# Four steps to a turn of the loop, with the next step's first products made at the end of a step

## The edit

The loop runs four turns of four steps; the four steps stand one behind the other in the program, and only the fourth ends in a turn of the loop. In the first three, the transposes of the next step's first features (into a buffer of their own, `F0`), its context keys and values and its queries are issued within the last steps of the convolution stage and just behind it, on all engines. In the last mix, the gates of the first sequence now stand ahead of the products with W_k, and those of both sequences follow each other. TensorE leaves out a wait for a semaphore value that the same program has already awaited. The context is loaded ahead of the band loads, the buffer KA lies elsewhere, and one table load of ScalarE and the clearing of V1 on GpSimd are moved.

```diff
+UNROLL = 4
+ROUNDS = ITERS // UNROLL
+class Step:
+    def __init__(self, rnd, s):
+        self.rnd, self.s = rnd, s
+    def __mul__(self, n):
+        return self.rnd * (UNROLL * n) + self.s * n
+    def __add__(self, n):
+        return Step(self.rnd, self.s + n)
...
-        KA = carve(o_cols, 0, [P, KD, NB * T])
+        KA = carve(h_cols, 2 * D, [P, KD, NB * T])
+        F0 = carve(qk_cols, 1024, [P, KD, NB, T])
...
 # TensorE
-            with pe.Fori(0, ITERS) as it:
-                turn, readers = [0] * len(RINGS), {}
+            with pe.Fori(0, ROUNDS) as rnd:
+                turn, readers, seen = [0] * len(RINGS), {}, {}
+                for s in range(UNROLL):
+                    it = step(rnd, s)
+                    def held(sem, at, n):
+                        if seen.get(sem, (-1, -1)) < (at.s, n):
+                            seen[sem] = (at.s, n)
+                            pe.wait_ge(sem, due(sem, at, n))
...
+                    def in_next(work, *args):
+                        nonlocal it
+                        it = step(rnd, s + 1)
+                        work(*args)
+                        it = step(rnd, s)
...
+                    def first_features(bb, ring):
+                        for m in range(KD):
+                            b = take(("fT", 0, m, bb), ((feat0_a, feat0_v)[m], bb), ring)
+                            for t in (2 * bb, 2 * bb + 1):
+                                if m == 0:
+                                    pe.wait_ge(x0_ready, due(x0_ready, it, t))
+                                last = tp(b[:, (t % 2) * P:(t % 2 + 1) * P], xn0[:, t, m * P:(m + 1) * P], ident[:])
+                            last.then_inc(full_of(("fT", 0, m, bb)), 1)
+                    def first_queries(m, ring):
+                        pe.wait_ge(feat0_a, due(feat0_a, it, NB - 1))
+                        pe.wait_ge(feat0_v, due(feat0_v, it, NB - 1))
+                        to_columns(("q1", m), (q1_ready, m), W["L0_xattn_Wq"], m, lambda k, bb: F0[:, k, bb, :], ring=ring)
+                    if s == 0:
+                        context_keys(0)
+                        for bb in range(NB):
+                            context_values(bb, 0)
+                        for bb in range(NB):
+                            first_features(bb, 0)
+                        for m in range(KD):
+                            first_queries(m, 0)
...
                     if u == H + 14:
                         to_features(8, xn, 0, ring=3)
+                        if s < UNROLL - 1:
+                            if u == len(CONV) - 5:
+                                in_next(first_features, 0, 2)
+                            if u == len(CONV) - 3:
+                                in_next(first_features, 1, 2)
+                            if u == len(CONV) - 2:
+                                in_next(context_keys, 2)
+                            if u == len(CONV) - 1:
+                                in_next(context_values, 0, 2)
+                            if u == len(CONV):
+                                in_next(context_values, 1, 3)
+                            if u == len(CONV) + 1:
+                                in_next(first_queries, 0, 0)
                 heads_to_tokens(1)
+                    if s < UNROLL - 1:
+                        in_next(first_queries, 1, 0)
                 to_features(7, xn, 1)
...
-                for bb in range(NB):
-                    if bb == 1:
-                        to_features(8, xn, 1)
+                    mixed_gates(0, 0)
+                    to_features(8, xn, 1)
+                    mixed_keys(0, 1)
+                    mixed_keys(1, 2)
+                    mixed_gates(1, 3)
...
+                    if s == UNROLL - 1:
                 pe.wait_ge(sg_ready, due(sg_ready, it, NT - 1))
                 pe.wait_ge(sg_part, due(sg_part, it, NT - 1))

 # ScalarE
+                    if s < UNROLL - 1:
+                        in_next(first_queries, 0)
                 mixed(0)
-                ahead(ACT.Sigmoid)
                 features(7, 1)
+                    if s < UNROLL - 1:
+                        in_next(first_queries, 1)
+                    ahead(ACT.Sigmoid)

 # VectorE
+                        if s < UNROLL - 1 and u in (len(CONV) - 4, len(CONV) - 2):
+                            in_next(first_features, (u - (len(CONV) - 4)) // 2)
+                    if s < UNROLL - 1:
+                        in_next(context_keys)
+                        in_next(context_values)
                 tokens_out(NB - 1)
...
                 features(7, 1)
-                mixed(0)
+                    mixed(0, 0)
                 add_conv(1)
                 moments(5, 1, halves_of(x))
                 normalised(5, 1, whole_of(x), xn)
+                    mixed(0, 1)
                 features(8, 1)
-                mixed(1)
+                    mixed(1, 0)
+                    mixed(1, 1)

 # GpSimd
+                    if s == 0:
                 pool.wait_ge(kv1_ready, due(kv1_ready, it, 0))
                 for t in range(NT):
+                        if s > 0:
+                            pool.wait_ge(xo_ready, due(xo_ready, Step(rnd, s - 1), t))
                     g.tensor_tensor(x[:, t, :], xin[:, t, :], W["L0_xattn_bo"][:], ALU.add).then_inc(xb_ready, 1)
```

More of the change, by code:

```diff
@@ L45 @@
 BR = 4
+MIXED = ((1, 0), (0, 1))
 DR = 3
@@ new lines, in _, with take, seq, to_features @@
+            with pe.Fori(0, ROUNDS) as rnd:
[6 more added lines that the diff above has]
+                            pe.wait_ge(sem, due(sem, at, n))
+                    def take(key, read, ring=0):
+                        b = RINGS[ring][turn[ring] % len(RINGS[ring])]
+                        turn[ring] += 1
+                        if b in readers:
+                            held(*readers[b])
+                        readers[b] = (read[0], it, read[1])
+                        place[now[0], key] = (b, fills[b])
+                        fills[b] += 1
+                        return bank[b]
+                    def seq(m, bb):
+                        return F[:, m, bb, 1:T + 1]
+                    def to_features(n, src, bb, ring=0):
+                        for m in range(KD):
+                            b = take(("fT", n, m, bb), ((feat_a, feat_v)[m], feat_at(n, bb)), ring)
+                            for t in (2 * bb, 2 * bb + 1):
+                                if m == 0:
+                                    pe.wait_ge(tok_ready, due(tok_ready, it, tok_at(n, t)))
+                                last = tp(b[:, (t % 2) * P:(t % 2 + 1) * P], src[:, t, m * P:(m + 1) * P], ident[:])
+                            last.then_inc(full_of(("fT", n, m, bb)), 1)
+                    def features_in(n, bb):
+                        held(feat_a, it, feat_at(n, bb))
+                        held(feat_v, it, feat_at(n, bb))
+                    def to_tokens(key, reader, w, n=D, shift=False, src=None, col=0, ring=0):
+                        t = key[-1]
+                        b = take(key, reader, ring)
+                        for k in range(KD):
+                            if src is None:
+                                lhs = F[:, k, t // 2, tile_cols(t, 1 if shift and k == 1 else 0)]
+                            else:
+                                lhs = src(k)[:, t * P:(t + 1) * P]
+                            last = mm(b[:, 0:n], lhs, w[:, k, col:col + n], start=k == 0, stop=k == KD - 1)
+                        last.then_inc(full_of(key), 1)
+                    def to_columns(key, reader, w, m, rhs, part=None, ring=0):
+                        if part in (None, 0):
+                            b = take(key, reader, ring)
+                        else:
+                            b = bank_of(key)
+                        for bb in range(NB) if part is None else (part,):
+                            for k in range(KD):
+                                last = mm(b[:, bb * T:(bb + 1) * T], w[:, k, m * P:(m + 1) * P], rhs(k, bb), start=k == 0, stop=k == KD - 1)
+                        if part != 0:
+                            last.then_inc(full_of(key), 1)
+                    def in_next(work, *args):
[3 more added lines that the diff above has]
+                        it = step(rnd, s)
+                    def context_keys(ring):
+                        pe.wait_ge(ctx_in, due(ctx_in, it, 0))
+                        b = take(("k1",), (kv1_ready, 0), ring)
@@ L687, in queries_keys @@
                         for m in range(KD):
                             for k in range(KD):
-                                last = mm(b[:, m * T:(m + 1) * T], W["L1_xattn_W" + name][:, k, m * P:(m + 1) * P], seq(k, bb), start=k == 0, stop=k == KD - 1)
-                        last.then_inc(full_of(key), 1)
-                def values(bb):
-                    for t in (2 * bb, 2 * bb + 1):
-                        to_tokens(("v3", t), (v3_ready, t), W["L1_xattn_Wv"], ring=5 * bb)
-                def scores(first):
```

(244 more changed lines are left out.)

1491 lines of the change are left out of this document (677 added, 814 removed).

## The program it belongs to

```python
x = x + _L0_xattn_ref(_layernorm(x, axis=-1), ctx_1024, ctx_1024, mask_1x1xSxS2_ik0, ...)
x = x + _L0_ffn_ref(_layernorm(x, axis=-1), ...)          # 2 layers, local attention, window 128
x = x + _L1_xattn_ref(_layernorm(x, axis=-1), ctx_1024, ...)   # scores convolved 3x3, causal
x = x + _L1_ffn_ref(_layernorm(x, axis=-1), ...)

# _L0_xattn_ref: 16 heads of 16
q, k, v = _split_heads(Q @ Wq.T + bq), _split_heads(K @ Wk.T + bk), _split_heads(V @ Wv.T + bv)
scores = jnp.einsum('bhqd,bhkd->bhqk', q, k) * scale
scores = jnp.where(mask == 0, -1e9, scores)
z = jnp.einsum('bhqk,bhkd->bhqd', jax.nn.softmax(scores, axis=-1), v)
...
# _L1_ffn_ref
xr = mu_r * x + (1.0 - mu_r) * x_prev
xk = mu_k * x + (1.0 - mu_k) * x_prev
r = jax.nn.sigmoid(jnp.einsum('btc,dc->btd', xr, W_r))
k = jnp.einsum('btc,dc->btd', xk, W_k)
out = r * jnp.einsum('btc,dc->btd', jnp.square(jax.nn.relu(k)), W_v)
```

## The kernel as it stood

| | before |
|---|---|
| time, median of 3 runs (lowest to highest) | 7033.64 us (7033.16 to 7034.57) |
| the profiled execution's own time | 7045.81 us |
| span of its trace | 7044.0 us |
| mean granted clock of TensorE | 0.948 |
| TensorE busy | 6332.1 us (90%) |
| VectorE busy | 4182.5 us (59%) |
| ScalarE busy | 3053.8 us (43%) |
| GpSimd busy | 2418.1 us (34%) |
| chain that ended last | TensorE 55%, issue 24%, VectorE 15%, ScalarE 4%, GpSimd 2% |

### One profiled run, no edit

The page is one execution under the profiler, slowest core; times in us unless marked ns, Lnnn a source line. Parts: engine busy times, 40 slices in busy tenths (PEclk is TensorE's granted clock), DMA queues, the critical chain, the costliest instruction groups (busy, mean ns, idle before and its releaser), DMA issues.

```text
span 7044.0 us, 118667 instructions
## 1 busy us (share of the span) xinstructions
PE 6332.1 (90%) x38174; PEld 4930.0 (70%) x38430; DVE 4182.5 (59%) x11135; ACT 3053.8 (43%) x6816; POOL 2418.1 (34%) x2979
## 2 busy tenths in 40 slices
PE   6699898999989899898999989899898999989899
PEld 3477676776867677676776767677676776767677
DVE  4465566556565665566556565665666566565655
ACT  1244444344443444444344443444444354444444
POOL 0124244143332424244143432424334153423424
PEclk7699999999999999999999999999999999999999
DMA  3001010010100101010010100101010010200101
GB/s 113 7 7 45 7 32 25 7 51 1 47 11 18 40 7 44 7 33 25 7 51 1 48 10 21 37 7 44 7 37 21 7 51 1 50 7 24 34 7 47
DMA packets 313125, 184.34 MB, mean 26 GB/s; under 512 B 15252, under 2 KB 310164, under 8 KB 312468
## 3 DMA queue, kind: packets, MB, share of 16 engines
q1 hardware_dynamic: 312468, 176.08, 9.7%
HBM read 165.52 MB, written 10.52 MB: 25 GB/s over the span
## 4 chain that ended last, share of the span: by engine, by line
PE 55%; issue 24%; DVE 15%; ACT 4%; POOL 2%; DVEq 0%; ACTq 0%; SPq 0%; DMA 0%; POOLq 0%
PE bank L742 14%; PE bank L473 7%; PE bank L484 6%; PE bank L707 4%; PE bank L753 4%; PE bank L771 3%; PE bank L675 2%; DVE h_cols L1305 2%; DVE e_cols L1213 2%; PE bank L647 2%; PE bank L594 2%; PE bank L626 1%; DVE ss L1292 1%; DVE sums L1259 1%; DVE o_cols L1314 1%
## 5 line engine op out<-in xcount | busy, mean ns | idle before, releaser
L742 PEld LDWEIGHTS bank<-qk_cols,o_cols 128*128 128x128 f32 x8192 | 955.6, 191 | 163.2 <-issue 161.5
L742 PE MATMUL bank<-qk_cols,o_cols 128*128 128x129 f32 x8192 | 1041.7, 280 | 6.5 <-DVE mx L1454 6.5
L855 ACT ACTIVATE e_cols<-e_cols,mx 128x256 f32<-128x256 f32 (+1 forms) x2048 | 859.6, 477 | 240.0 <-DVE mx L1215 226.8
L1534 POOL TENSOR_TENSOR rstd<-rstd,half 128x2 f32<-128x2 f32 x160 | 112.0, 700 | 2302.6 <-DVE rstd L1169 2302.6
L1584 POOL TENSOR_TENSOR o_cols<-h_cols 128x256 f32<-128x256 f32 x1024 | 621.7, 628 | 750.0 <-DVE h_cols L1405 653.2
L1564 POOL TENSOR_TENSOR h_cols<-h_cols,rotl 128x256 f32<-128x256 f32 x512 | 545.5, 1084 | 805.4 <-DVE h_cols L1305 805.4
L861 ACT COPY e_cols<-bank 128x512 f32<-128x512 f32 (+1 forms) x1152 | 666.4, 579 | 220.1 <-PE bank L633 107.0
L1444 DVE TENSOR_TENSOR e_cols<-bank,third 128x512 f32<-128x512 f32 x512 | 353.9, 691 | 627.2 <-ACT third L965 626.5
L473 PE MATMUL bank<-w_qkv,F 128*128 128x512 f32 x1536 | 686.9, 597 | 37.3 <-DVE h_cols L1305 26.3
L484 PE MATMUL bank<-F,w_w 128*128 128x256 f32 x2816 | 621.0, 379 | 23.3 <-DVE F L1202 23.3
L484 PEld LDWEIGHTS bank<-F,w_w 128*128 128x128 f32 x2816 | 527.1, 189 | 102.6 <-ACT F L847 30.0
(11 more groups left out here) (235 smaller groups left out, 11493.9 us busy)
## 6 DMA issues: line engine op xcount, KB each, us to landing
qk_cols<-tap_rows SPq DMA_DIRECT2D x512, 260.0 KB, 3.4
xin<-in_x SPq DMA_DIRECT2D x17, 512.0 KB, 3.5
out<-y SPq DMA_DIRECT2D x16, 512.0 KB
w_qkv<-in_L_ffn_wqkv SPq DMA_DIRECT2D x2, 1536.0 KB, 9.8
w_w<-in_w1p SPq DMA_DIRECT2D x2, 1408.0 KB, 13.8
ctxT<-in_ctxT SPq DMA_DIRECT2D x16, 154.0 KB, 3.3
tap_rows<-F SPq DMA_DIRECT2D x4, 514.0 KB, 7.4
w_w<-in_w2p SPq DMA_DIRECT2D x2, 768.0 KB, 12.5
```

What stands on the lines that cost most here:

```text
L742: last = mm(b[:, lo:lo + P + 1], S4[:, (u + 1) % DR, n, jt, :], band[:, (u + 1) % BR, n, jt:jt + P + 1][:, ::-1], start=j == 0 and jt == 0 ...
L855: last = f(e, e, ACT.Exp, bias=mx[:, u % ER, g:g + 1], scale=sign)
```

## Timing with the edit

New time over old: 0.9771, so faster.

| | before | after |
|---|---|---|
| time, median (lowest to highest) | 7033.40 us (7026.26 to 7034.57) | 6873.70 us (6862.52 to 6880.87) |
| ratio, 95% interval | | 0.9771 (0.9759 to 0.9783) |
| profiled execution's own time | 7045.81 us | 6873.42 us |
| mean granted clock of TensorE | 0.948 | 0.954 |

A forecast was written before the change was run, and what follows sets the result against it. No engine was taken as full at step borders, where a chain of waits bounds; 12 borders at 16.35 - 6.4 + 0.7, counted 10.7 to 11 us each, gave 7034 - 130 - 3, about 6900 us, between 6855 and 6960.

The forecast's parts named there:

- the main mechanism: At 12 of 15 step borders, next step's first products move into the step before, so scores follow the last product directly.
- The sum: Whole kernel: 12 borders at 10.7 to 11 us each, 130 us, plus 3 us from the four other steps.
- the moved work: Next step's context keys, values, first features and queries: 9.87 us of TensorE, about 3.5 us of it falling into idle time.
- the smaller changes: In the four steps without work made ahead: a little gain from reordering, 3 us in all.
- the order of gates and keys: In the waits of a step's last products: reordering may give back 0.5 to 1 us, taken as 0.7.
- The turn of the loop: At every step border: 4.9 us each, 73.2 us over 15; after the change 12 borders have none.
- The longer end of a step: Last convolution steps and behind: 9.87 us of added TensorE work, 3.5 us absorbed by idle time, leaving 6.4 us.
- The rival: Last convolution steps: inserted products delay the chain beyond their length, four bodies issue 10 us a step slower; 7060 us, chance unstated.

## Looking back

### Why the prediction was right, and which of its terms were off

The prediction was about 6900 us, between 6855 and 6960; the kernel took 6873.7 us, 159.7 us less than before. The direction and the size were right, and so was the main mechanism. The sum had 133 us. Of the 27 us more, by rough account, the moved work gave about 21 (it cost 4.6 us a step at the same clock, where 6.4 were counted) and the smaller changes about 16 (27 us, where 11 were counted with the order of gates and keys); slower last additions, which were not foreseen, took back 8 (0.7 us in 12 steps). That this comes so near is luck, for each ratio below is uncertain by some 10 us.

**Main cause.** TensorE no longer stands between two steps. At 12 of 15 borders, the 16.3 us between the last addition of a step and the first mask addition of the next went to nothing (-0.08 us, they overlap). Two things made this in about equal parts, and taking them away one after the other shows their sizes. With the smaller changes alone and one step to a turn, the ratio to the kernel before was 0.9962 (0.9947 to 0.9976); with four steps to a turn and no work ahead, 0.9869 (0.9853 to 0.9886); with the work ahead, 0.9771 (0.9759 to 0.9783). So the smaller changes gave about 27 us, the lost turns 65 us (5.5 us at each of 12 borders), and the work ahead 69 us (5.7 us each). With two steps to a turn, hence 8 such borders, the kernel took 6910.45 us, so the gain goes with the number of borders. The 65 us hold more than the jump itself: without a turn TensorE also no longer waits for VectorE's last readers, and it leaves out waits across the steps of one body. These were not tried apart.

**The turn of the loop** was put at 4.9 us a border, and that is what TensorE waits there: 73.2 us in 15 borders became 14.3 us in 3. About half a microsecond of it passes until VectorE has read the last product; 4.41 us followed at the border that was read. The sum took away the whole border, 16.35 us, of whatever it was made, and 16.4 us went. What it did not see is that a part of that was the clock. Behind the turn, the product for the context keys ran at half the clock at all borders before, 2.42 us for its eight instructions (466 ns each at the median); with the turn taken away and nothing made ahead it ran at the full clock at all 12 borders, in 1.21 us (294 ns). Such a border took 10.8 us on the mean, 5.5 us less than before: 9.9 us in the five borders that stayed at 1.00, and 11.4 to 11.6 us in the seven where the clock fell later. How the 5.5 us divide between the wait and the clock is not shown, since TensorE also began 1.8 us before the end of the last addition in such a border, where it had begun 4.0 us behind it.

**The longer end of a step** was put at 6.4 us, 9.87 us of moved products less 3.5 us of idle time that takes them in. Idle time and overlap took in 3.7 us, as forecast, though only 0.3 us of it between the last convolution steps and 3.4 us behind them. The products were put too dear: keys and values had been read behind the turn, where the clock was low, with 2.42 and 2.82 us, and took 1.22 and 2.12 us in their new place. Together with queries and transposes that makes 8.3 us: 7.1 us behind the convolutions and 1.2 us of transposes within them. Where the clock stayed at 1.00, the stretch from the last convolution product to the last mix's values took 23.4 us without work ahead and 27.1 us with it. Windows over such stretches before, without and with a fall of the clock (us, then busy time and instructions of TensorE, its weight loads, VectorE, ScalarE, GpSimd, then the granted clock, the DMA share, GB/s; 102 matmul instructions in both):

```profile
4062.90:4086.70 23.80, 17.99 (x102) 12.92 (x102) 11.50 (x36) 11.40 (x25) 1.54 (x3) 1.00 0.01 1
6588.80:6615.80 27.00, 21.16 (x102) 15.27 (x102) 11.55 (x35) 11.38 (x25) 1.45 (x3) 0.87 0.00 1
```

The same after, first without work ahead, then with it, then with it and a fall of the clock:

```profile
5199.20:5222.60 23.40, 18.43 (x102) 12.78 (x101) 11.41 (x35) 11.59 (x25) 0.70 (x1) 1.00 0.00 1
6026.30:6053.40 27.10, 24.24 (x133) 17.90 (x133) 15.87 (x44) 12.75 (x27) 0.70 (x1) 1.00 0.00 1
6433.20:6461.50 28.30, 25.68 (x133) 19.18 (x133) 15.75 (x44) 12.77 (x27) 0.70 (x1) 0.94 0.00 1
```

7.1 us of products lengthen this stretch by 3.7 us; the rest fell into TensorE's waits for the other engines (its idle time in the stretch went from 5.0 to 2.9 us) or overlapped with other products. With 0.9 us in the convolution stage the price of the moved work is 4.6 us, where 6.4 us were counted. Another 0.7 us in the last additions belong to the border without a turn and not to the moved work: they took 3.47 us before and 4.15 us at such a border without work ahead too. On the mean of all steps all this is only 3.1 us beside the kernel before, for two reasons. The low clock fell into this stretch in 14 of 16 steps before (26.0 us on the mean, 27.0 us in eight of them) and in three of the 12 steps with work ahead after; and the smaller changes alone had brought the mean to 24.6 us.

**The order of gates and keys** was given 0.7 us a step as an estimate. No gain of it shows: with the old order put back the kernel took 6874.78 us, 1.1 us more than with the new.

**The smaller changes** were given about 3 us for the steps without work ahead, beside the order. With them alone the kernel took 7011.41 us, 25 us less than the kernel before beside it (7036.04 us). Of these, 8.0 us belong to the table load for the sigmoid, which now stands behind the copy of the features that TensorE waits for. The rest lies, by the traces, mostly in the local part of a step, between the cross attention and the first convolution product (240.3 us before, 239.2 us with these changes, 18 us over 16 steps); this is rough, because the traced execution before took about 10 us more than the median beside that run. Which of the others (waits left out, context loaded earlier, buffer moved, clearing moved) brings it was not tried, and stays open.

**The rival**, that the inserted products would hold up the pipeline of the convolutions by more than their length and four bodies in a row would issue more slowly, did not come about: the convolution stage went from 113.32 to 114.19 us, 0.9 us for 1.2 us of transposes, and four bodies in a row did not slow the rest: with nothing made ahead, the local part took 239.5 us with four steps to a turn and 239.2 us with one.

### What to carry to other kernels

Where a hardware loop ends in a chain that goes from engine to engine, look for three prices at its border: the turn, the first products of the next step, and the low clock in which these run behind the idle time. A window over the border with its granted clock shows all three. The independent first products of the next step were cheap inside the end of this one (3.7 us for 7.1 us of work), as that end has waits on other engines. Here the steps stand in one body for that; one body that makes the first products for its own next turn was not tried. Read such a cost in stretches with the same granted clock: one and the same stretch of work took 23.8 and 27.0 us here.

### What the runs showed of the hardware

The low clock was worth as much as whole changes. In the kernel before, the end of a step took 23.8 us at a granted clock of 1.00 and 27.0 us at 0.87, with 102 matmul instructions and 5.8 us of TensorE idle in both. One and the same product took 296 ns an instruction at the full clock (2.4 GHz) and 466 ns at half of it (1.2 GHz).

VectorE slowed beside GpSimd. The last additions of a step, on VectorE, read two tensors from SBUF; after the change, GpSimd's additions for the next step wait for them and run beside the following ones. The addition on VectorE, before and after (duration in ns: min/median/max):

```profile
L1506 DVE TENSOR_TENSOR y<-x,h_cols x64: 424/424/427, 716.0 to 7040.2; 128x256 f32<-128x256 f32 x64
```

```profile
L1639 DVE TENSOR_TENSOR y<-x,h_cols x64: 424/649/725, 716.8 to 6867.5; 128x256 f32<-128x256 f32 x64
```

The 36 additions that ran beside one of GpSimd took 646 to 725 ns, the other 28 took 424 to 427 ns. It costs 0.7 us at each border without a turn. The Trainium skill, on the page "SBUF — State Buffer", section "SBUF: two separate sides", says that VectorE and GpSimd share a port pair which an instruction of VectorE with two SBUF inputs needs, and that the later one waits. By that rule the multiplication between these additions, with one input from PSUM, should keep its time, and the trace agrees: it stayed at 0.41 to 0.42 us after.
